# A skewed LSTM: no spare products beside the recurrence, input products of four steps at once, state copies split between two engines

### What does this kernel compute?

```python
cols = rows[:, None] + jnp.arange(w)[None, :]
skewed = jnp.zeros((b, c, h, 2 * w - 1)).at[:, :, rows[:, None], cols].set(x)   # row r is moved right by r
i2s = einsum('oc,bchy->bohy', W2, skewed) + b2
xs = moveaxis(i2s[:, :, :, :w], 3, 0)                    # 256 steps, one for each column
def step(carry, xt):
    pc, ph = carry                                       # cell and hidden state, (b, 32, 256 rows)
    ph_shift = ph moved down by one row
    g = xt + einsum(W1[:, :, 0], ph_shift) + einsum(W1[:, :, 1], ph) + b1
    o, f, i = sigmoid(g of the first three groups of 32); gg = tanh(g of the last)
    nc = f * pc + i * gg
    nh = o * tanh(nc)
    return (nc, nh), nh
```

### What was edited?

The spare product of each step is left out (six and a half stay ahead of the first step, five before). For the first 120 steps one input product covers four steps, for steps 120 to 143 two steps; the products of the next block are issued in pieces behind the hidden products of the present one, in the other half of `sums`. From step 144 the `HIGH` half of the second chain's state is computed by VectorE from the gates instead of being copied by ScalarE, the first chain's copy stays on ScalarE, and the order of both engines' work changes. The gates, the forget part and the cell's tanh of a chain now lie in one PSUM bank. The image's later columns are waited for in four parts.

```diff
+EDGE = 120
...
-        through = vals[:, 1, 1]
-        spare = vals[:, 1, 0]
+        through = vals[:, 0, 1]
+        spare = vals[:, 1, 1]
...
+        def single(t):
+
+            j = t // BATCH if t < EDGE else EDGE // BATCH + (t - EDGE) // 2
+            tau, n = t % (BATCH if t < EDGE else 2), rows(t)
+            return [sums[:, j % 2, k, tau * n:(tau + 1) * n] for k in range(2)]
...
-            for half in range(2):
-                for k in range(HALF // PART):
-                    load(sp, half, PART * k, PART * (k + 1), CW, W, rest_loaded[half])
+            for k in range(HALF // PART):
+                for half in range(2):
+                    load(sp, half, PART * k, PART * (k + 1), CW, W, rest_loaded[k])
...
-            for _ in range(5):
+            for _ in range(6):
                 warm(WARM)
 
             pe.wait_ge(wx_ready, 1)
             for k in range(2):
                 ins = nc.tensor.matmul(through[:, k:k + 1], tile(wx[0], k), st[:, 0:1], start=True, stop=True)
             ins.then_inc(mean_through, 1)
+            warm(WARM // 2)
 
             pe.wait_ge(ready, 1)
 
-            def input_sums(c, t, r0, r1):
-                used = LOW if t < EARLY else slice(0, P)
+            def loads(t):
                 if t == 0:
                     pe.wait_ge(first_loaded, 16 * NB)
                 if t == EARLY:
                     for half in range(2):
                         pe.wait_ge(block_loaded[half], 16 * NB)
-                if t == CW:
-                    for half in range(2):
-                        pe.wait_ge(rest_loaded[half], N_REST)
+                if t >= CW and (t - CW) % PART == 0 and (t - CW) // PART < HALF // PART:
+                    pe.wait_ge(rest_loaded[(t - CW) // PART], N_REST)
+
+            def input_piece(to, t, steps, k, r0, a, b):
+
+                half = a // HALF
+                used = LOW if t < EARLY else slice(0, P)
+                x0 = (a - HALF * half) * (WX - 1) + PAD + t - HALF * half
+                x = img[used, x0:x0 + (b - a) * (WX - 1)].rearrange("p (r w) -> p w r", w=WX - 1)[:, 0:steps]
+                nc.tensor.matmul(to[:, :, a - r0:b - r0], tile(wx[half], k)[used], x, start=a == r0, stop=True, skip_group_check=True)
+
+            starts = [*range(0, EDGE, BATCH), *range(EDGE, ALONE, 2)]
+
+            def pieces(j):
+
+                t = starts[j]
+                n, steps = rows(t), BATCH if t < EDGE else 2
+                cut = [(0, HALF), (HALF, n)] if n > HALF else [(0, n)] if n <= HALF // 2 else [(0, n // 2), (n // 2, n)]
+                each = [[(k, a, b) for a, b in cut] for k in range(2)]
+                if len(cut) == 2 and steps == BATCH:
+                    each = [[(k, a, b)] for k in range(2) for a, b in cut]
+                return t, n, steps, each
+
+            def issue(j, turn):
+                t, n, steps, each = pieces(j)
+                if turn == 0:
+                    loads(t)
+                    for k in range(2):
+                        if j >= 2:
+                            pe.wait_ge(gates_ready[k][0], starts[j - 1])
+                for k, a, b in each[turn]:
+                    to = sums[:, j % 2, k, 0:steps * n].rearrange("p (s r) -> p s r", s=steps)
+                    input_piece(to, t, steps, k, 0, a, b)
+
+            def input_sums(c, t, r0, r1):
+                loads(t)
                 for k in range(2):
-                    if c == 0 and t:
-                        pe.wait_ge(gates_ready[k][0], done(0, t - 1))
-                    if c == 1 and t > ALONE:
-                        pe.wait_ge(gates_ready[k][1], done(1, t - 1))
-                    for half in range(2):
-                        a, b = max(r0, HALF * half), min(r1, HALF * (half + 1))
-                        if a >= b:
-                            continue
-                        x0 = (a - HALF * half) * (WX - 1) + PAD + t - HALF * half
-                        x = img[used, x0:x0 + (b - a) * (WX - 1)].rearrange("p (r w) -> p r w", w=WX - 1)[:, :, 0]
-                        nc.tensor.matmul(sums[:, c, k, a - r0:b - r0], tile(wx[half], k)[used], x, start=a == r0, stop=False)
-
-            def hidden_sums(c, t, r0, r1):
+                    pe.wait_ge(gates_ready[k][c if t > ALONE else 0], done(c if t > ALONE else 0, t - 1))
+                    to = sums[:, c, k, 0:r1 - r0].rearrange("p (s r) -> p s r", s=1)
+                    input_piece(to, t, 1, k, r0, r0, r1)
+
+            def hidden_sums(to, c, t, r0, r1):
                 if t <= ALONE:
                     if t:
                         pe.wait_ge(hid_ready, t)
@@ -1173,15 +1206,24 @@
                     if c == 1:
                         pe.wait_ge(high_ready[1], t - ALONE)
                 for k in range(2):
-                    nc.tensor.matmul(sums[:, c, k, 0:r1 - r0], tile(wh, k), hid[:, (t - 1) % RING, r0:r1],
-                                     start=False, stop=True).then_inc(sums_ready[k][c], 1)
-
-            for t in range(STEPS):
+                    nc.tensor.matmul(to[k], tile(wh, k), hid[:, (t - 1) % RING, r0:r1],
+                                     start=False, stop=True, skip_group_check=True).then_inc(sums_ready[k][c], 1)
+
+            for turn in range(len(pieces(0)[3])):
+                issue(0, turn)
+            for j, t0 in enumerate(starts):
+                _, n, steps, _ = pieces(j)
+                each = pieces(j + 1)[3] if j + 1 < len(starts) else []
+                for tau in range(steps):
+                    t = t0 + tau
+                    hidden_sums(single(t), 0, t, 0, n)
+                    gap = steps // len(each) if each else 0
+                    if gap and tau % gap == 0:
+                        issue(j + 1, tau // gap)
+            for t in range(ALONE, STEPS):
                 for c, r0, r1 in chains(t):
                     input_sums(c, t, r0, r1)
-                    hidden_sums(c, t, r0, r1)
-                if t + 1 < ALONE:
-                    warm(WARM if rows(t) <= HALF else WARM // 2)
+                    hidden_sums([sums[:, c, k, 0:r1 - r0] for k in range(2)], c, t, r0, r1)
...
-            def shifted(c, t, r0, r1):
-                h, to = hid[:, t % RING], r1 + more(t, r1)
-                act.wait_ge(low_ready[c], t + 1 - ALONE)
-                nc.scalar.copy(h[HIGH, r0 + 1:to + 1], h[LOW, r0:to]).then_inc(high_ready[c], 1)
+                nc.scalar.activation(vals[LOW, c, 0, 2 * THIRD:2 * THIRD + r1 - r0], cell[:, r0:r1], ACT.Tanh, scale=0.5).then_inc(tanh_ready[c], 1)
+
+            def shifted(t):
+                h = hid[:, t % RING]
+                act.wait_ge(low_ready, t + 1 - ALONE)
+                nc.scalar.copy(h[HIGH, 1:HALF + 1], h[LOW, 0:HALF]).then_inc(high_ready[0], 1)
 
             for t in range(ALONE):
-                gates(0, t, 0, rows(t))
+                first_gates(single(t)[0], 0, t, 0, rows(t))
+                last_gates(single(t)[1], 0, t, 0, rows(t))
                 tanh_of_cell(0, t, 0, rows(t))
             for t in range(ALONE, STEPS):
-                gates(0, t, 0, HALF)
+                n = rows(t) - HALF
                 if t > ALONE:
-                    shifted(1, t - 1, HALF, rows(t - 1))
+                    tanh_of_cell(1, t - 1, HALF, rows(t - 1))
+                first_gates(sums[:, 0, 0, 0:HALF], 0, t, 0, HALF)
+                last_gates(sums[:, 0, 1, 0:HALF], 0, t, 0, HALF)
+                first_gates(sums[:, 1, 0, 0:n], 1, t, HALF, rows(t))
                 tanh_of_cell(0, t, 0, HALF)
-                gates(1, t, HALF, rows(t))
-                shifted(0, t, 0, HALF)
-                tanh_of_cell(1, t, HALF, rows(t))
-            shifted(1, STEPS - 1, HALF, H)
+                last_gates(sums[:, 1, 1, 0:n], 1, t, HALF, rows(t))
+                shifted(t)
+            tanh_of_cell(1, STEPS - 1, HALF, H)
...
+            def fc(c, r0, r1):
+                return vals[LOW, c, 0, THIRD:THIRD + r1 - r0]
...
+            def second_hidden(t):
+                dve.wait_ge(tanh_ready[1], done(1, t))
+                new_hidden(LOW, 0, 1, t, HALF, rows(t))
+                new_hidden(HIGH, 1, 1, t, HALF, rows(t)).then_inc(high_ready[1], 1)
+
             for t in range(ALONE, STEPS):
                 if t > ALONE:
-                    new_hidden(1, t - 1, HALF, rows(t - 1))
+                    second_hidden(t - 1)
+                old_part(0, t, 0, HALF)
+                new_part(0, t, 0, HALF)
                 new_cell(0, t, 0, HALF)
-                new_hidden(0, t, 0, HALF)
+                old_part(1, t, HALF, rows(t))
+                free(t)
+                dve.wait_ge(tanh_ready[0], done(0, t))
+                new_hidden(LOW, 0, 0, t, 0, HALF).then_inc(low_ready, 1)
+                new_part(1, t, HALF, rows(t))
                 new_cell(1, t, HALF, rows(t))
-            new_hidden(1, STEPS - 1, HALF, H)
+            second_hidden(STEPS - 1)
```

More of the change, by code:

```diff
@@ L1006 @@
 WARM = 512
+THIRD = 160
 LOW, HIGH = slice(0, NB * C), slice(NB * C, 2 * NB * C)
```

(64 more changed lines are left out.)

### What did one profiled run look like?

One profiled execution on the slowest core, in us unless ns is written; L12 is line 12 of the kernel. 1 busy time (PEld: TensorE's weight loads), 2 busy tenths in 40 slices (PEclk: granted clock), 3 DMA queues, 4 the chain that ended last, 5 costly groups with the idle time before them and its releaser, 6 DMA issues.

```text
span 1524.7 us, 17276 instructions; the slowest of 8 cores (1499.7 to 1524.7 us)
## 1 busy us (share of the span) xinstructions
PE 1284.0 (84%) x5920; PEld 828.7 (54%) x5920; DVE 685.1 (45%) x2269; ACT 555.3 (36%) x1624; POOL 441.1 (29%) x412
## 2 busy tenths in 40 slices
PE   0596995743799999969999988888899999989993
PEld 0232332332544433345676655557799999977762
DVE  4345222364726542222223345555555555566662
ACT  0121221404442312211122233333366666677772
POOL 0121120003511111003433455444433333334442
PEclk9997998775989999965555599999955555599997
DMA  9697897969754458649921030301202001201204
GB/s 196 148 317 206 189 336 200 245 133 194 148 146 120 114 142 201 155 78 194 183 32 24 1 55 1 56 1 23 34 1 43 13 1 17 39 1 26 31 0 56
DMA packets 267097, 156.39 MB, mean 103 GB/s; under 512 B 158752, under 2 KB 258656, under 8 KB 266976
## 3 DMA queue, kind: packets, MB, share of 16 engines
q1 hardware_dynamic: 210240, 86.05, 29.1%
q10 hardware_dynamic: 46400, 35.14, 8.8%
q0 software_dynamic: 10368, 34.09, 8.3%
HBM read 70.56 MB, written 50.59 MB: 79 GB/s over the span
## 4 chain that ended last, share of the span: by engine, by line
PE 34%; DVE 10%; ACT 9%; issue 2%; POOL 0%; DMA 0%; SPq 0%; DVEq 0%; POOLq 0%
PE sums_ls L1176 15%; PE sums_ls L1163 11%; PE vals_ls L1129 7%; ACT vals_ls L1198 4%; DVE hid_ls L1283 3%; DVE ig_ls L1265 3%; DVE cell_ls L1268 3%; ACT vals_ls L1206 3%; ACT gate_ls L1201 2%; DVE vals_ls L1262 1%; ACT hid_ls L1211 0%; POOL chunk_ls L1321 0%; DMA st_ls<-stats 0%; DVE wx L1252 0%; DVE hid_ls L1287 0%
## 5 line engine op out<-in xcount | busy, mean ns | idle before, releaser
L1163 PEld LDWEIGHTS sums_ls<-img_ls,wx 128*128 128x128 f32 (+1 forms) x1568 | 327.3, 258 | 107.4 <-issue 84.1
L1163 PE MATMUL sums_ls<-img_ls,wx 128*128 128x128 f32 (+18 forms) x1568 | 377.6, 378 | 0.5 <-DVE bias L1256 0.3
L1176 PE MATMUL sums_ls<-hid_ls,wh 128*128 128x128 f32 (+18 forms) x1472 | 321.2, 353 | 46.4 <-DVE hid_ls L1283 25.5
L355 PE MATMUL cps_l<-xb_l,wf_l 128*64 128x512 f32 x744 | 336.0, 606 | 0.0
L1176 PEld LDWEIGHTS sums_ls<-hid_ls,wh 128*128 128x128 f32 x1472 | 265.9, 254 | 115.4 <-DVE hid_ls L1283 44.3
L1321 POOL TENSOR_SCALAR chunk_ls<-hid_ls 64x512 f32<-64x512 f32 (+15 forms) x98 | 135.7, 1385 | 493.0 <-ACT hid_ls L1211 243.2
L1198 ACT ACTIVATE vals_ls<-sums_ls,bias 128x128 f32<-128x128 f32 (+18 forms) x368 | 114.9, 312 | 266.0 <-PE sums_ls L1176 260.7
L1129 PE MATMUL vals_ls<-ones_ls,wh 128*128 128x512 f32 (+1 forms) x296 | 202.2, 776 | 7.3 <-POOL ones_ls L1305 7.3
L1262 DVE SCALAR_TENSOR_TENSOR vals_ls<-vals_ls,cell_ls 64x128 f32<-64x128 f32 (+18 forms) x368 | 93.5, 254 | 245.8 <-ACT vals_ls L1198 238.5
L503 ACT ACTIVATE oc_l<-cps_l,nb_l 128x512 f32<-128x512 f32 x128 | 87.7, 687 | 313.0 <-PE cps_l L355 243.7
L353 PE MATMUL cps_l<-xa,wf_l 128*64 128x512 f32 x384 | 180.3, 619 | 3.4 <-issue 2.9
(11 more groups left out here) (160 smaller groups left out, 884.2 us busy)
## 6 DMA issues: line engine op xcount, KB each, us to landing
x<-oc_l ACTq DMA_DIRECT2D x252, 128.0 KB, 3.0
xb_l<-xa POOLq DMA_DIRECT2D x64, 258.0 KB, 4.9
xb_l<-xa_l POOLq DMA_DIRECT2D x64, 258.0 KB, 3.8
out_dram<-chunk_ls SPq DMA_DIRECT2D x30, 512.0 KB, 9.4
img_ls<-x SPq DMA_DIRECT2D x16, 896.0 KB, 19.1
xa<-in_x_dram SPq DMA_DIRECT2D x32, 256.0 KB, 11.4
xa_l<-in_x_dram SPq DMA_DIRECT2D x32, 256.0 KB, 15.7
xa<-x SPq DMA_DIRECT2D x8, 1024.0 KB, 27.9
```

Of the source, the lines that this page charges most:

```text
L355: ins = nc.tensor.matmul(cps[2 * C:P, b], wf[u][:, dw], copy_b[:, :, dw:dw + W], **f)
L1163: nc.tensor.matmul(sums[:, c, k, a - r0:b - r0], tile(wx[half], k)[used], x, start=a == r0, stop=False)
L1176: nc.tensor.matmul(sums[:, c, k, 0:r1 - r0], tile(wh, k), hid[:, (t - 1) % RING, r0:r1], start=False, stop=True).then_inc(sums_ready[k][c], 1)
```

### What were the times without the change?

| what | value |
|---|---|
| time, median of 3 runs (lowest, highest) | 1528.19 us (1525.32, 1542.29) |
| the profiled execution: its time, and the span of its slowest core | 1526.56 us, 1524.7 us |
| mean granted TensorE clock of that core | 0.806 of full speed |
| TensorE matmuls busy | 1284.0 us, 84% of the span |
| TensorE weight loads busy | 828.7 us, 54% |
| VectorE, ScalarE, GpSimd busy | 45%, 36%, 29% |
| spare products, line 1129 | 296 records, 202.2 us busy |
| the LSTM's input products, line 1163 | 1568 records, 377.6 us |
| the LSTM's hidden products, line 1176 | 1472 records, 321.2 us |

### Faster or slower?

Change in run time: -2.7%.

| | before | after |
|---|---|---|
| median (lowest, highest) | 1526.76 us (1524.72, 1542.29), 4 runs | 1486.10 us (1482.49, 1533.00), 4 runs |
| profiled execution, span of the slowest core | 1524.7 us | 1483.7 us |
| mean granted TensorE clock of that core | 0.806 | 0.729 |

The change makes the kernel faster: the ratio of the times is 0.973, 95% interval 0.9701 to 0.976. The highest time of each is from a slow execution (in that of the changed kernel the four cores of one die had a clock of about 0.70, the other four of about 0.74) and is left out of the ratio.

The account below looks back on a forecast made before the run. The prediction took the LSTM's chain of steps as the bound, with TensorE bounding it up to step 56. Its terms, -56 + 33 - 4 = -27 us, gave 1501 us, range 1480 to 1528 us.

Parts of the forecast that it names:

- The waiting for a turn on TensorE up to step 56: LSTM steps to 56: finished state no longer waits behind spare and input products; saves 34 + 22 = 56 us.
- The second term: The 32 steps after the first 24: saving of 0.8 falling to 0.5 us a step, 22 us.
- The clock from step 56 to 143: Steps 56 to 143: without spare products the clock stays at 1.2 GHz, costing 33 us.
- The term of 0.37 us a step: Steps 56 to 143: four hidden passes take 1.10 us instead of 0.73; 88 x 0.37 = 33 us.
- Batching four steps' input products: Steps 56 to 143: batched input products fit in the gap behind the hidden passes at either clock.
- The step that failed: From step 144: weight loads fill 37.26 of 40 us; moved copy gives almost nothing, some 4 us at full clock.
- The forecast of the other side, 1560 us,: Whole kernel: low clock costs 62 us, later clock rise 15, early gain only 45; slower by over 1%: chance 0.12.

### Why was the prediction right in its sign, and where it was 15 us short?

The kernel went from 1526.76 to 1486.10 us, ratio 0.973 (0.9701 to 0.976). The main cause is the work from step 144 on: with that part of the change alone the kernel took 1494.80 us, ratio 0.9796, and steps 144 to 255 took 363.3 us instead of 395.4. There the copy of the second chain's state no longer stands in ScalarE's queue: with only that copy taken out of the kernel before, and the state written by VectorE, it took 1496.42 us, ratio 0.9804. The first stage, of which the change is mostly made, is close to a draw: it gave 56 us up to step 56 and took 41 back by step 144. Without spare products and with the split load, but with nothing else of the change, the ratio was 0.9915.

- **The waiting for a turn on TensorE up to step 56 was forecast at 56 us (34 in the first 24 steps, 22 in the next 32) and measured 56.1 (32.1 and 24.0).** The new state waited 1.42 us behind the spare and the input product, and waits 0.06 now. The second term was a little generous by its own figures: 0.8 falling to 0.5 us over 32 steps makes about 21 us, not 22. And the forecast had in it only the order and number of TensorE's products. With only the spare products left out the kernel took 1528.46 us, no gain, as TensorE reached step 32 about 39 us earlier and then stood 18 us for the load of the image's later columns. The change loads and awaits them in four parts; the forecast passed over that line of the diff, and it carries 17 us: with the spares left out and the load in four parts, and nothing else, the first 56 steps took 143.0 us, as in the changed kernel (143.4).
- **The clock from step 56 to 143 was forecast to stay at 1.2 GHz, and it did; the cost was forecast at 33 us and was 41.2.** The term of 0.37 us a step, the stretch of the product alone, was mis-sized: the first gates come 0.30 us later and the second gates another 0.16, 0.46 in all. That it is the clock was shown by spare products put back from step 48 on alone: the clock rose, these 88 steps took 235.3 us instead of 275.3, and the whole took 1444.94 us. The Trainium skill ("TensorE: Matmul & The Clock Gate", Part 1) says that a monitor sets the clock by how busy the engine has been recently; by that rule the clock stays low where the spares leave, and in this stretch the traces agree (from 900 to 960 us TensorE is busy 38.36 of 60 us at 0.50 without them, and 52.92 of 60 at 1.00 with them from step 48 on). In another stretch they don't, as told at the end.
- **Batching four steps' input products was forecast to fit in the gap; it does, and it is worth nothing by itself.** With single input products, no spares and the load in four parts, steps 0 to 144 took 417.7 us, in the changed kernel 418.7.
- **The step that failed is the one from step 144 on, forecast at 4 us and measured 30.** It held that weight loads, 37.26 busy of 40 us, were the bound, that their number stays, and that so a moved copy gives almost nothing. They were close to a bound at the low clock but not at it: a step with as many weight loads took 3.58 us after and 3.80 before, 6% less, and the loads now fill 39.35 of 40 us. The 2.74 us of 40 that the forecast's own row left free, 7% of a step, were put at nothing. At the full clock the loads were far from a bound (27.89 of 40 us busy from 1380 to 1420 us before, 31.15 after), and there most of the gain lies: 17.5 of the 30 us come behind step 200, where the forecast had 4. The path was a copy of the second chain's state that stood in ScalarE's queue behind two tanhs of 0.34 and 0.37 us; it ended at 1117.58 us and the second chain's hidden product began at 1117.69. With only that copy moved ahead of the two tanhs, still on ScalarE, a step at the low clock took 3.50 to 3.55 us instead of 3.79 to 3.85. At the full clock that move makes a step longer (3.49 to 3.59 us instead of 3.20 to 3.26), as the first chain's gates then wait behind the copy, and the whole stayed at 1526.09. Given to VectorE, with the old order of all else, the copy's removal gave 3.09 us a step at the full clock and 1496.42 us for the whole; the rest of the change brings these steps to 2.95. That this is the new order of ScalarE's work, which puts the first chain's copy right behind its state (0.03 us instead of 0.23), is read from the timeline; no run has it alone.
- **The forecast of the other side, 1560 us,** took 0.7 us a step for the low clock and a later rise of it in the last stage. The clock rose earlier instead: in steps 192 to 200 on the eight cores of the changed kernel, in steps 201 to 205 on those of the kernel before. On the slowest core steps 200 to 208 took 2.93 us each after and 3.64 before, and before the change 3.20 in the steps right behind these, at the full clock; by that about 3.5 of the 30 us are the earlier rise, an estimate. Why it rises earlier was not tried.

The terms forecast were -56, +33 and -4, together -27 us and 1501. Measured they are -56.1, +41.2 and -30.0, with 4.3 us more before the first step and 0.4 less behind the last: -41.0 on the slowest cores.

### What carries over to other kernels?

Filler products are worth their time only where they lift the clock and something on the path runs faster by it: here they cost 56 us in the first 56 steps, which ran at the low clock with them all the same, and paid 41 us in the 88 steps behind these. With them from step 48 on alone the kernel took 1444.94 us. Weight loads that are busy 93% of a stretch leave 7%, which was about the whole gain here at the low clock: look in the timeline for what the next product on the path waited for, and at where that stood in its engine's queue. When a stage is made faster, look up which loads it will now reach before they have landed.

### What did the runs show of the hardware?

- TensorE's clock stayed at 1.2 GHz through stretches in which its matmul records fill all the time. From 1140 to 1180 us the changed kernel has 40.00 us busy of 40 at 0.50, and the kernel before has 20.00 of 20 at 0.50 just ahead of step 56; with spare products from step 48 on alone the clock was full at 26.06 busy of 30. So the busy share of the profile alone doesn't tell whether the clock will rise. The Trainium skill ("TensorE: Matmul & The Clock Gate", Part 1) ties the clock to how busy the engine has been recently; read as this share, that does not hold here, and the measurement decides.
- With the same spare products the clock rose in step 56 on every core of the kernel before, whether the core got there at 847 or at 871 us, and so it did in the three other kernels with all the spares. It rose in step 48 or 49 on every core where they began at step 48, with input products in batches of four steps. So it did not hang on the time. What makes the difference wasn't tried.
- One core of the kernel before entered the LSTM with the clock still full and held it up to about step 24 (0.98 from 670 to 720 us, 0.50 behind that): its first 24 steps took 50.4 us, those of the slowest core 90.2, and its span was 1499.7 us against 1524.7. The same program on the same chip has cores at either level there. At the full clock a step with its spare took 2.04 to 2.15 us, less than the 2.42 without spares at the low one, so there the spares did not cost what they cost the others. At step 32 this core stood 16.5 us for the image's later columns.
- Weight loads merged in the timeline as 0.97 us for four are followed by the next four 0.85 us after their start: groups overlap, and their durations do not add up. Their busy time as a union does: with the copy moved, 186 loads took 40.00 of 40 us at the low clock, 0.215 us each, so 3.44 us for the 16 of a step, and the steps there took 3.47 to 3.49 us. Whether the loads or the matmuls, busy 40.00 us as well, set that pace is not shown.
